# Four label chunks split among three engines during the attention, in a fused recommender tower

## What was changed

The first `FORE = 4` chunks are placed 30, 55, 80 and 105 products after block 0 is complete, while VectorE still adds up the last attention group. Six of their ten rows are multiplied by GpSimd and summed by ScalarE, 30 products later in the loop. Chunks 4 to 7 then go into the same four buffers, due 42 products after the chunk that was there; chunks 8 to 11 are the first in the other four buffers, due where chunks 4 to 7 were. Loads are still issued in order of `c`. Chunk 4 and those after it are placed from chunk 3 on at the old distances; the blocks after the first still wait for their own products. Copying `out8` for the labels of block 0 now waits for the sums of absolute values, which use the same space.

```diff
-MORE = 56
+FORE = 4
+MORE = 56 + FORE
 def label_slot(c):
+    if c < FORE:
+        return c, 1
     if c < MORE:
-        return c % SBUFS, c // SBUFS + 1
-    n, turn = (c - MORE) % TBUFS, (c - MORE) // TBUFS + 1
-    return n, turn + (MORE // SBUFS if n < SBUFS else 0)
+        n, turn = (c - FORE) % SBUFS, (c - FORE) // SBUFS + 1
+    else:
+        n, turn = (c - MORE) % TBUFS, (c - MORE) // TBUFS + 1
+        turn += (MORE - FORE) // SBUFS if n < SBUFS else 0
+    return n, turn + (n < FORE)
 def pool_rows(c):
-    return 0 if c in LABEL_X else 3 + (1 - c % 2)
+    return 6 if c < FORE else 0 if c in LABEL_X else 3 + (1 - c % 2)
 def shared(n):
-    return max(0, n - len(LABEL_X))
+    return min(n, FORE) + max(0, n - len(LABEL_X))
...
         x = later(x, (13, 13, 20, 20)[t]) if c % LC else max(later(DONE[t], 18), later(x, 14))
-        if c == 0:
+        if c < FORE:
+            x = later(DONE[0], 30 + 25 * c)
+        if c == FORE:
             x = max(x, later(SUMMED[GROUPS - 1], 2))
...
+SUMS_AT = {later(LABEL_X[c], 30): c for c in range(FORE)}
+FIRST_LOADS = {c if c < FORE else c + FORE: c for c in range(SBUFS)}
+LOAD_AT = [PREFETCH[FIRST_LOADS[c]][0] if c in FIRST_LOADS else later(LABEL_X[c - FORE], 42) if c < SBUFS
+           else later(LABEL_X[c - SBUFS], 8) for c in range(len(LABEL_X) + SBUFS)]
...
-                while sent < SBUFS and PREFETCH[sent][0] <= now:
-                    sp.wait_ge(s_add, adds(PREFETCH[sent][1] + 1, 0))
+                while sent < len(LOAD_AT) and LOAD_AT[sent] <= now:
+                    if sent in FIRST_LOADS:
+                        n = FIRST_LOADS[sent]
+                        sp.wait_ge(s_add, adds(PREFETCH[n][1] + 1, 0))
...
                     label_load(sent)
                     sent += 1
...
-                while sent >= SBUFS and sent - SBUFS in LABEL_X and sent < MORE + SBUFS \
-                        and later(LABEL_X[sent - SBUFS], 8) <= now:
-                    label_load(sent)
-                    sent += 1
...
-            for t in range(BT):
+            last_load(0)
+            for c in range(FORE):
+                label_products(c)
+            for t in range(1, BT):
                 last_load(t)
-            for c in range(len(LABEL_X), CHUNKS):
...
+            for c in range(len(LABEL_X), CHUNKS):
+                label_products(c)
...
                 dve.wait_ge(s_o8, t + 1)
+                if t == 0:
+                    dve.wait_ge(s_abs, FP * GROUPS)
...
+                if x in SUMS_AT:
+                    label_sums(SUMS_AT[x])
```

More of the change, by code:

```diff
@@ L658, in _ @@
                         first_left(t)
-                while sent < SBUFS and PREFETCH[sent][0] <= now:
-                    sp.wait_ge(s_add, adds(PREFETCH[sent][1] + 1, 0))
[L662 to L666, removed]
+                while sent < len(LOAD_AT) and LOAD_AT[sent] <= now:
+                    if sent in FIRST_LOADS:
+                        n = FIRST_LOADS[sent]
+                        sp.wait_ge(s_add, adds(PREFETCH[n][1] + 1, 0))
+                        if n == SBUFS - 1:
+                            sp.wait_ge(s_hx, EC * BT)
+                        if HOMES[n] == SBUFS - 1:
+                            sp.wait_ge(s_cr, DONE[0] + 1)
                     label_load(sent)
@@ L731, in last_load, with label_products @@
                             pool.dma_start(to[:, m, :], src).then_inc(s_last, 16)
-            for t in range(BT):
-                last_load(t)
-            for c in range(len(LABEL_X), CHUNKS):
+            def label_products(c):
                 t = c // LC
@@ L744, in _ @@
                 ins.then_inc(s_lp, 1)
+            last_load(0)
+            for c in range(FORE):
+                label_products(c)
+            for t in range(1, BT):
+                last_load(t)
+            for c in range(len(LABEL_X), CHUNKS):
+                label_products(c)
         @engines.vector
@@ L1089, in label_sums @@
                 t = c // LC
-                if t >= 2 and (c % LC == 0 or shared(c + 1) == 1):
+                if t >= 2 and (c % LC == 0 or c == len(LABEL_X)):
                     act.wait_ge(s_zx, 2 * (t - 1))
```

## The program it belongs to

```python
e = stack([tbl_f[ids[:, f]] for f in range(50)], axis=1)          # 512 x 50 x 300
q1, q2 = attn_pool(e, w1, b1, w2), attn_pool(e, w3, b3, w4)       # softmax over exp(scores)
h = concat([q1, q2]) @ w5 + b5                                    # 512 x 300
f6 = h @ w6 + b6
cross = h[:, iu] * h[:, ju] * (v @ v.T)[iu, ju]                   # 44850 pairs
f7 = cross @ w7 + b7                                              # w7: 44850 x 300
out8 = concat([f6, f7]) @ w8 + b8
z = einsum('bu,bku->bk', out8, label_embedding)                   # labels: 512 x 200 x 300
y = relu(relu(concat([z, dense_ctx]) @ W_top1 + b_top1) @ W_top2 + b_top2) @ W_top3
```

## Baseline

| | |
|---|---|
| time, median of 3 runs | 1044.51 us (1041.96 to 1045.34) |
| the profiled execution | 1040.77 us, span 1038.9 us |
| PE / DVE / ACT / POOL busy | 85% / 75% / 55% / 32% |
| chain that ended last | PE 58%, DMA 16%, DVE 16% |
| label row product and sum on DVE (L934, stream buffers) | 489 in 192.9 us |
| label row product on POOL (L743, stream buffers) | 71, mean 903 ns |
| label row sum on ACT (L1096, stream buffers) | 71, mean 441 ns |
| bytes moved | 322.12 MB, mean 310 GB/s |

### Profiler output for the unedited kernel

The page is one execution under the profiler, slowest core; times in us unless marked ns, Lnnn a source line. Parts: engine busy times, 40 slices in busy tenths (PEclk is TensorE's granted clock), DMA queues, the critical chain, the costliest instruction groups (busy, mean ns, idle before and its releaser), DMA issues.

```text
span 1038.9 us, 13533 instructions
## 1 busy us (share of the span) xinstructions
PE 884.9 (85%) x3566; PEld 653.2 (63%) x3566; DVE 779.4 (75%) x2818; ACT 571.3 (55%) x1589; POOL 327.8 (32%) x359
## 2 busy tenths in 40 slices
PE   1778989999999999999979999999999999881212
PEld 0456656777677677777757777777777677650212
DVE  5882997868989899597839873497877466679674
ACT  2643796958767476544225432443544368776543
POOL 7777777453415200020000001000000213336774
PEclk9788999999999999999989999999999989995555
DMA  8646998889767856587999988888999999989992
GB/s 258 228 119 171 373 352 289 281 314 338 246 208 247 272 171 222 202 311 285 342 417 416 418 317 319 257 340 333 351 347 377 345 406 409 412 307 429 424 424 127
DMA packets 88276, 322.12 MB, mean 310 GB/s; under 512 B 12070, under 2 KB 47600, under 8 KB 77960
## 3 DMA queue, kind: packets, MB, share of 16 engines
q1 hardware_dynamic: 75144, 287.64, 73.4%
q0 software_dynamic: 12288, 33.29, 10.7%
q10 hardware_dynamic: 768, 0.34, 0.1%
HBM read 320.24 MB, written 0.95 MB: 309 GB/s over the span
## 4 chain that ended last, share of the span: by engine, by line
PE 58%; DMA 16%; DVE 16%; issue 5%; POOL 3%; ACT 1%; SPq 1%; POOLq 0%; DVEq 0%; ACTq 0%
PE acc L1277 49%; DMA stream<-in_lab 7%; DMA raw<-in_w 6%; DVE room L775 5%; PE xp L1215 4%; DVE early L838 4%; DVE cross L872 2%; POOL stream L708 2%; DVE stream L934 2%; DMA second<-h_rows 2%; PE xp L1245 1%; PE xp L1336 1%; PE acc L1296 1%; DMA stream<-in_pair,idx 1%; PE xp L1326 1%
## 5 line engine op out<-in xcount | busy, mean ns | idle before, releaser
L1277 PE MATMUL acc<-raw,cross 128*128 128x300 f32 (+1 forms) x2840 | 738.3, 420 | 29.3 <-ACT raw L1035 12.0
L1277 PEld LDWEIGHTS acc<-raw,cross 128*128 128x128 f32 (+1 forms) x2840 | 537.9, 191 | 219.5 <-issue 21.7
L1035 ACT ACTIVATE raw<-raw,g 128x300 f32<-128x300 f32 (+2 forms) x850 | 384.1, 532 | 234.1 <-DMA raw<-in_w 232.6
L872 DVE TENSOR_TENSOR cross<-first,second 128x640 f32<-128x640 f32 (+1 forms) x276 | 222.6, 823 | 133.5 <-DMA second<-h_rows 60.2
L708 POOL DMA_INDIRECT stream<-in_pair,idx x200 | 204.0, 1020 | 132.7 <-DVE early L838 62.8
L934 DVE CUSTOM_DVE_ANT_0 stream<-stream,xp 128x300 f32<-128x300 f32 x489 | 192.9, 460 | 9.0 <-DMA stream<-in_lab 8.7
L775 DVE SCALAR_TENSOR_TENSOR room<-stream,wsc 128x300 f32<-128x300 f32 x400 | 168.6, 466 | 8.9 <-DMA stream<-in_pair,idx 8.5
L731 POOL DMA_DIRECT2D room<-h_rows x30 | 20.6, 989 | 451.2 <-DVE cross L884 334.5
L967 ACT ACTIVATE xp<-stream 128x300 f32<-128x300 f32 x200 | 84.1, 421 | 42.6 <-DMA stream<-in_pair,idx 30.3
L743 POOL TENSOR_TENSOR stream<-stream,o 128x300 f32<-128x300 f32 x71 | 61.8, 903 | 95.5 <-DMA stream<-in_lab 92.3
L838 DVE SCALAR_TENSOR_TENSOR early<-stream,room,early 128x301 f32<-128x301 f32 x192 | 90.4, 527 | 0.0
(11 more groups left out here) (95 smaller groups left out, 365.7 us busy)
## 6 DMA issues: line engine op xcount, KB each, us to landing
raw<-in_w SPq DMA_DIRECT2D x178, 750.0 KB, 6.3
stream<-in_lab SPq DMA_DIRECT2D x56, 1500.0 KB, 11.1
spare<-in_lab SPq DMA_DIRECT2D x9, 1500.0 KB, 11.6
early<-in_lab SPq DMA_DIRECT2D x9, 1500.0 KB, 14.2
second<-h_rows SPq DMA_DIRECT2D x44, 256.0 KB
raw<-in_lab SPq DMA_DIRECT2D x4, 1500.0 KB, 29.5
second<-h_rows SPq DMA_DIRECT2D x37, 128.0 KB
stream<-in_pair,idx POOLq DMA_INDIRECT x200, 4.8
```

Of the source, the lines that this page charges most:

```text
L872: ins = dve.tensor_tensor(cross[:, x % CR, 0:n, :], first[:, t, DG * s:DG * s + n, :], other.unsqueeze(1).broadcast_to([P, n, P]), ALU.mult)
L1035: act.activation(tile, tile, ACT.Copy, scale=g[0:rows_of(u, k), DG * u + k:DG * u + k + 1])\
L1277: ins = pe.matmul(acc[:, t, 0:E], cross[0:rows, x % CR, k, :], raw[0:rows, v % RAWS, k * E:(k + 1) * E], start=False, stop=x == DONE[t] an ...
```

## A guess before measuring

TensorE was taken to set the pace, almost without a gap except where label loads fall in one burst. 1044.5 us plus 6 (5.5 for loads, 0.5 for VectorE) gave 1050.5, shaded to 1049; range 1039 to 1057 us.

## Measured

New time over old: 1.0154, so slower.

The changed kernel takes 1059.3 us (median of 4 runs, 1057.86 to 1061.4) against 1043.24 us for the kernel before, run beside it: a ratio of 1.0154, with a 95% interval of 1.0135 to 1.0172. It is 16 us slower. The profiled execution's span is 1058.2 us.

The account below looks back on a forecast made before the run.

Parts of the forecast that it names:

- The step that failed: VectorE, full around 450 us, gets 5 us more work, which its lead should nearly cover: 0.5 us charged.
- The term for the load burst: Near 501 us seven label chunks leave together instead of six; one and a half extra chunks ahead of w7 charged, 5.5 us.
- the one forecast: Near 501 us, w7 loads held up behind label chunks in the queue, 3.7 us per extra chunk.
- Nothing is won back: Chunks 20 and later keep their places and the tail's bytes are the same, so no time is regained there.
- The way to the other side: Three loads moved forward drain before the burst, VectorE recovers early, the 8 us loss vanishes: 1036.5 us; faster had chance 0.19.
- The direction: Whole kernel: slower, at chance 0.56, against faster 0.19 and within 0.3% 0.25.

## Looking back

### Why the prediction was wrong

**The main cause was not in the prediction.** The kernel became 16 us slower, 1059.3 against 1043.2. About 12 us of that come from GpSimd's row products running beside VectorE's attention sums. The same 48 sums went from a mean of 533 ns to 687 ns, and the `h` products of the last block started 11.6 us later in relation to the transposes of the group before. With GpSimd's products alone taken out of the changed kernel, it took 1047.5 us and the sums 529 ns; with such products alone put into the kernel before, on memory that nobody used, it took 1048.8 us and the sums 664 ns.

**The step that failed** is the one on VectorE: it gets 5 us more work near 450 us, "which its lead should nearly cover: 0.5 us" (the lead is the `cross` tiles that it has ready before TensorE needs them). For the row products themselves this held: with them and without GpSimd, `h` started only 0.7 us later than before. What it left out is that the six rows moved to GpSimd are not free for VectorE; they stood in the sum at nothing. The sums took 7.8 us more and the 17 `cross` tiles (which TensorE multiplies with w7) about 1.2 us more (17 times 891 less 822 ns), in a stretch from 431 to 478 us in which VectorE had no idle time.

The lead of VectorE over TensorE can be spent once. Its size is an estimate, VectorE's extra work less what TensorE waited for `cross` tiles: with GpSimd's products alone added to the kernel before, 8.2 less 2.9 us (6.8 us for the sums, 1.4 for 20 tiles); in the changed kernel, 13.7 less 7.9 us (9.0 for sums and tiles, 4.7 for twelve label rows of 0.39 us); with all rows on VectorE, 11.7 less 6.5 us. So it is some 5 to 6 us each time. In the changed kernel the label rows use most of it up, and the slow-down then falls on TensorE almost whole. TensorE's clock adds to it: after its waits 50 instructions took 2.6 us longer than at the undisturbed rate. That is why GpSimd's products cost 11.8 us in the changed kernel and only 5 us in the kernel before, where the lead was still there. In the kernel before VectorE was full only from about 430 to 467 us: in the four slices of 26 us from 415 to 519 us it was busy for 5, 9, 7 and 8 tenths.

The Trainium skill has the rule on its page "SBUF — State Buffer", section "Who interferes with whom": a VectorE instruction with two SBUF inputs contends with a GpSimd instruction that reads SBUF, one with at most one SBUF input, outside the 2-port performance modes, does not. The trace agrees on both sides. The attention sum has two such inputs and went from 0.46 us (1.85 us for four) to 1.03 us (4.12 us for four) inside a burst of GpSimd. The label row product of VectorE has its second operand in PSUM; four of them, inside the burst of GpSimd products that began at 438.21 us, took 0.46 to 0.47 us each, as they did at the end of the kernel (462 ns), where GpSimd multiplies label rows beside them too. In the timeline of VectorE, a label row and, right behind it, four sums in that burst:

```profile
438.50 0.46 DVE L955 CUSTOM_DVE_ANT_0 stream<-stream,xp 128x300 f32<-128x300 f32 x1
...
440.43 4.12 DVE L856 SCALAR_TENSOR_TENSOR early<-stream,room,early 128x301 f32<-128x301 f32 x4
```

**The term for the load burst was right in mechanism, and about right in size.** The prediction said that seven label loads instead of six would leave together ahead of the w7 slices, and charged 5.5 us. Eight left together, and the stretch behind them grew by 6.2 us in the profile. With GpSimd's products out and chunk 7 loaded 22 products earlier, six left together again and the kernel took 1044.0 us, a ratio to before of 1.0002; 3.6 us of the median came back. The wait that shows in the changed kernel is another than the one forecast, VectorE's 16.4 us for label chunk 7; but with chunk 7 and those after it used 15 products later (and GpSimd's products out) that wait shrank and TensorE waited 8.81 us for the w7 slice instead, at 1048.9 us in all. Both waits are of one queue. How the 6 us divide between the size of the burst and its moment stays open. One figure of the working was off: by the placement rules chunk 4 is used 50 products sooner, not 40.

**"Nothing is won back" held** in the profiles: from block 1's transposes to the end both kernels take 380.2 us.

**The way to the other side did not come.** It was that three loads moved forward would drain before the burst and that VectorE would recover early, for 1036.5 us. The loads moved forward did not shrink the burst, since chunk 7's own load stayed late and held 8 to 10 back, and VectorE was slowed. The direction, slower, was right through the loads alone, the smaller part of the loss. The sum was 6 us, 5.5 for the loads and 0.5 for VectorE; the loads measured 3.6 us by the medians and 6.2 in the profile, and the rest of the 16 us is GpSimd's effect on VectorE.

### What to carry to other kernels

Before work is moved to GpSimd to relieve VectorE, look at what VectorE runs at that time: with two SBUF inputs per instruction it is slowed while GpSimd computes (here from 0.46 to 1.03 us), and doing all rows on VectorE cost the same here (1058.5 against 1059.3 us). The place for such sharing is beside instructions that read one operand from PSUM, as in the tail of this kernel, where a VectorE row kept its 0.39 us and a GpSimd product took 0.78 us. And a load that is due late in a queue that works in order holds back those behind it; here eight loads then left as one burst ahead of those that TensorE needs.

### What the runs showed of the hardware

The slow-down hits only some instructions of VectorE, and it hits GpSimd less. After the change, in the tail, GpSimd and VectorE work side by side on the label rows, with the second operand of VectorE in PSUM (timelines of GpSimd and of VectorE):

```profile
974.45 8.61 POOL L753 TENSOR_TENSOR stream<-stream,o 128x300 f32<-128x300 f32 x11 [3.31 <-DVE o L938]
```

```profile
974.88 0.47 DVE L955 CUSTOM_DVE_ANT_0 stream<-stream,xp 128x300 f32<-128x300 f32 x1
...
975.28 0.46 DVE L955 CUSTOM_DVE_ANT_0 stream<-stream,xp 128x300 f32<-128x300 f32 x1
```

Here a GpSimd product takes 0.78 us (8.61 / 11) and VectorE starts a row every 0.39 us, as without GpSimd. Beside the attention sums a GpSimd product took 0.98 to 1.14 us (5.89 / 6, 6.01 / 6 and 6.81 / 6), and a sum 1.03 us. In the burst from 421.42 us, where VectorE did label rows and one `cross` tile and then waited, a product took 0.89 us (5.31 / 6). One sum and one product undisturbed would need 0.46 + 0.78 = 1.24 us one after the other; together they took little more than a microsecond, so they neither ran freely beside each other nor fully in turn.
